# Ten of sixteen embedding chunks placed between the attention's steps

## The diff under test

- The two blocks become one. `FRONT` = 6 chunks are embedded ahead of the attention. Chunk u of the other ten has its stages at fixed places of the attention's steps, counted in quarters of a step from `first_quarter(u)`; chunks are `PACE` = 18 steps apart.
- A late chunk uses a single PSUM bank, `psE`, for all of its matmuls in turn; q and k pass through it in halves.
- The maximum of 1024 keys becomes two of 512 keys, each in one bank, in a ring of three banks (`MRING`; two until the first chunks have left). DVE joins the two by `min` of the negated values once per 8 steps. A step now has four such units in place of two of 1024.
- POOL takes the addition of the cluster bias of late chunks and the two subtractions of the split for all chunks but the first two.
- The first maxima are scored in slots 6 to 8, when half of the first sequence's terms at a time is loaded.
- Loads of a sequence's terms are spread over the steps of the sequence before; rings `EMBS` go from 6 to 5 and `STORED` from 3 to 2.

```diff
-EMBS = 6
-STORED = 3
+EMBS = 5
+STORED = 2
-MRING = 2
+FRONT = 6
+BY_DVE = 2
+PACE = 18
+SLOTS_A = max(FRONT + 4, 9)
+SRING, MRING, PRING = 3, 3, 4
+MFIRST = 2
+MAX_SLOTS = {(6, 0): (0, 6), (6, 1): (6, 14), (7, 0): (14, 20), (7, 1): (20, 30), (8, 0): (30, 38), (8, 1): (38, 48)}
...
+def first_quarter(u):
+    return GH * (0 + PACE * (u - FRONT))
...
+    psS = [ps(f"psS{i}") for i in range(SRING)]
+    psM = [ps(f"psM{i}") for i in range(MRING)]
+    psO = ps("psO")
+    psE = ps("psE")
...
+        @block.tensor
+            def score_maximum(n):
+                e, unit, half_keys = max_place(n)
+                batch, buf, gb, half, _ = place(e * SET)
...
+                if max_before[n]:
+                    pe.wait_ge(max_free, max_before[n])
...
+                for q in range(P // HP):
+                    last = nc.tensor.matmul(psM[max_bank[n]][q * HP:(q + 1) * HP, :],
+                                            qs[buf][0:DATA_ROWS, half, hh, at + q * HP:at + (q + 1) * HP],
+                                            ks[buf][0:DATA_ROWS, hh, half_keys * BANK:(half_keys + 1) * BANK], start=True, stop=True)
+                last.then_inc(max_scored, 1)
...
+            def embed_late(q):
+                for u in range(FRONT, CHUNKS):
+                    k = q - first_quarter(u)
+                    if k == 16:
+                        transpose_exp(u)
+                    if k == 22:
+                        coarse(u)
+                    if k == 43:
+                        transpose_silu(u)
+                    if k == 49:
+                        project_qk(u, 0)
+                    if k == 60:
+                        project_qk(u, 1)
+                    if k == 75:
+                        project_v(u)
+                    if k == 81:
+                        transpose_qk(u, 0)
+                    if k == 82:
+                        transpose_qk(u, 1)
...
+            for step in range(STEPS):
+                ahead = (step + LEAD) * M_STEP
+                for h in range(GH):
+                    score(step, h)
+                    if ahead < STEPS * M_STEP:
+                        score_maximum(ahead + h)
+                    embed_late(step * GH + h)
+                    if h == 1 and step:
+                        add_values(step - 1)
...
+        @block.scalar
+            def embed_late(q):
+                for u in range(FRONT, CHUNKS):
+                    k = q - first_quarter(u)
+                    if k == 9:
+                        exponentials(u, (0, 1))
+                    if k == 10:
+                        exponentials(u, (2, 3))
+                    if k == 19:
+                        copy_exp_t(u)
+                    if k == 36:
+                        norm_front(u, (0, 1))
+                    if k == 37:
+                        norm_front(u, (2, 3))
+                    if k == 39:
+                        tanh(u)
+                    if k == 43:
+                        copy_silu_t(u)
+                    if k == 75:
+                        copy_v(u)
+                    if k == 81:
+                        scale_qk(u, 0)
+                    if k == 89:
+                        round_full(u, 0)
+                    if k == 85:
+                        scale_qk(u, 1)
+                    if k == 91:
+                        round_full(u, 1)
+                    if k == 99:
+                        round_rest(u, 0)
+                    if k == 105:
+                        round_rest(u, 1)
...
+        @block.vector
+            def find_max(n):
+                e, unit, half_keys = max_place(n)
+                dve.wait_ge(max_scored, n + 1)
+                nc.vector.tensor_reduce(neg_max[e % 2][:, half_keys, unit:unit + 1], psM[max_bank[n]][:, :],
+                                        AX.X, ALU.max, negate=True).then_inc(max_free, 1)
+            def join_maxima(e):
+                dve.wait_ge(max_free, (e + 1) * M_SET)
+                nc.vector.tensor_tensor(both_max[e % 2][:, :], neg_max[e % 2][:, 0, :], neg_max[e % 2][:, 1, :],
+                                        ALU.min).then_inc(max_joined, 1)
...
+            def embed_late(q):
+                for u in range(FRONT, CHUNKS):
+                    k = q - first_quarter(u)
+                    if k == 4:
+                        peak(u)
+                    if k == 22:
+                        invert_sum(u)
+                        coarse_half(u)
+                    if k == 23:
+                        stats_front(u, (0, 1))
+                    if k == 30:
+                        stats_front(u, (2, 3))
+                    if k == 31:
+                        aggregate_front(u)
+                    if k == 40:
+                        silu(u)
+                    if k == 49:
+                        stats_back(u, 0)
+                    if k == 49:
+                        aggregate_back(u, 0)
+                    if k == 54:
+                        norm_back(u, 0)
+                    if k == 60:
+                        stats_back(u, 1)
+                    if k == 66:
+                        aggregate_back(u, 1)
+                    if k == 72:
+                        norm_back(u, 1)
...
+            for step in range(STEPS):
+                ahead = (step + LEAD) * M_STEP
+                for h in range(GH):
+                    if ahead < STEPS * M_STEP:
+                        find_max(ahead + h)
+                        if (ahead + h) % M_SET == M_SET - 1:
+                            join_maxima((ahead + h) // M_SET)
+                    embed_late(step * GH + h)
```

More of the change, by code:

```diff
@@ L59 @@
 GROUP_LOADS = (HALVES + 1) * len(Q_TERMS)
+FIRST_LOADS = 2 * HALVES * len(Q_TERMS)
 LOAD_TURNS = ((0, 1, 4), (2, 3, 5))
@@ L62 @@
 BIAS_ROWS = (PARTS - 1) * HP + 1
-STEPS = HALVES * TOKT
-PAIR = 2 * GROUPS * STEPS
-LEAD = TOKT + 4
-MRING = 2
+SET = TOKT
+GROUP_STEPS = HALVES * SET
+BATCH_STEPS = GROUPS * GROUP_STEPS
+STEPS = BATCH * BATCH_STEPS
+PAIR = 2 * BATCH_STEPS
+PAIRS = BATCH // 2
+LAST = STEPS - PAIR
+LEAD = SET + 4
 HTILES = TOKT // HALVES
-M_STEP = MAXES // TOKT
+M_STEP = MAXES * HALVES // SET
+M_SET = MAXES * HALVES
 PLACES = PARTS
@@ L72 @@
 CHUNKS = ITERS * WAYS
-MAX_SLOT = 8
-SLOTS_A = MAX_SLOT + FIRST_UNITS // 2
+FRONT = 6
+BY_DVE = 2
+PACE = 18
+SLOTS_A = max(FRONT + 4, 9)
+SP_SLOTS = max(FRONT + 3, 8)
+SRING, MRING, PRING = 3, 3, 4
+MFIRST = 2
+HELD = 6
+MAX_SLOTS = {(6, 0): (0, 6), (6, 1): (6, 14), (7, 0): (14, 20), (7, 1): (20, 30), (8, 0): (30, 38), (8, 1): (38, 48)}
+SPLIT_SLOT = 8
+TURN_AFTER = 41
+SUM_ROWS = 2 * HEADS
+PIECE = SUM_ROWS * SEQ // P
 def build(nc, x_idx, table, cluster_b, coarse_w, w_q, b_q, w_k, b_k, w_v, b_v, g_q, be_q, g_k, be_k,
@@ L89, in keep @@
             return ctx.enter_context(nc.sbuf_tensor(name, shape, dt))
[L91 to L96, removed]
+        c = {}
         c["ident"] = keep("ident", [P, P])
@@ L118, in build @@
                       w_o, b_o, router_t, w1_t, b1_c, w2_t, b2)
[L120 to L141, removed]
+        run(nc, ctx, c, loads, x_idx, table, qk_parts, v_rows, h_rows, o_cols, inv_l, max_rows, out)
 def add_bias(nc, c, dst, first, width):
@@ L157, in in_pieces @@
     return rows.rearrange("r (s n) -> r s n", n=piece)
-def preset(engine, sem, n):
-    engine.sem_inc(sem, n)
 def setup(nc, ctx, c, cluster_b, coarse_w, w_q, b_q, w_k, b_k, w_v, b_v, g_q, be_q, g_k, be_k,
@@ L785, in load_terms @@
-def load_terms(sp, batch, g, terms, qk_parts, into, loaded):
+def load_terms(sp, batch, g, terms, qk_parts, qs, ks, loaded):
     heads = slice(g * GH, (g + 1) * GH)
@@ L794, in load_terms, with load_first_terms, part @@
         for half in range(HALVES):
-            sp.dma_start(into["qs"][r, half, heads, :], part(0, Q_TERMS[i])[:, :, half * BANK:(half + 1) * BANK]).then_inc(loaded, 16)
-        sp.dma_start(into["ks"][r, heads, :], part(1, K_TERMS[i])).then_inc(loaded, 16)
+            sp.dma_start(qs[r, half, heads, :], part(0, Q_TERMS[i])[:, :, half * BANK:(half + 1) * BANK]).then_inc(loaded, 16)
+        sp.dma_start(ks[r, heads, :], part(1, K_TERMS[i])).then_inc(loaded, 16)
+def load_first_terms(sp, half, qk_parts, qs, ks, loaded):
+    at = slice(half * BANK, (half + 1) * BANK)
+    def part(a, n):
+        return qk_parts[0, a, n].rearrange("(h d) n -> d h n", d=HD)[:, 0:GH, at]
+    for i in range(len(Q_TERMS)):
+        r = slice(i * HD, (i + 1) * HD)
+        sp.dma_start(qs[r, half, 0:GH, :], part(0, Q_TERMS[i])).then_inc(loaded, 16)
+        sp.dma_start(ks[r, 0:GH, at], part(1, K_TERMS[i])).then_inc(loaded, 16)
 def load_values(sp, batch, v_rows, vs, v_loaded):
@@ new lines, in place, with max_place, max_banks @@
+def place(step):
+    batch = step // BATCH_STEPS
+    return batch, batch % 2, step // GROUP_STEPS % GROUPS, step // SET % HALVES, step % SET
+def max_place(n):
+    if n < M_SET:
+        return 0, n % MAXES, n // MAXES
+    return n // M_SET, n % M_SET // HALVES, n % HALVES
+def max_banks():
+    bank, before, last = [], [], {}
```

(235 more changed lines are left out.)

2288 lines of the change are left out of this document (1108 added, 1180 removed).

## What the kernel has to compute

```python
# 1 embedding
fine = fine_embed_w[ids]; p = softmax(loc_to_cluster_w.T[ids] + b)
h = concat([fine, p @ coarse_embed_w], -1)
# 2 attention, 8 heads of 16
xn = ln(ln(h)); s = silu(xn)
q = ln(s @ w_q + b_q, g_q, be_q) * 128 ** -0.5
k = ln(s @ w_k + b_k, g_k, be_k); v = s @ w_v + b_v
o = softmax(q @ k.T) @ v                     # per head
h = h + silu(o) @ w_o + b_o
# 3 experts: top 2 of 64 with a capacity of 128, one shared FFN 128-512-128
x = ln(h); probs, idx = top_k(softmax(x @ router_w.T), 2)
h = h + sum_over_kept(probs * (gelu(x @ w1.T + b1) @ w2.T + b2))
```

## Baseline

| | |
|---|---|
| Median of 3 runs | 1060.98 us |
| The profiled execution's own time | 1062.4 us |
| Its span | 1060.6 us |
| PE busy | 981.8 us, 93% of the span |
| DVE busy | 908.1 us, 86% |
| ACT busy | 786.7 us, 74% |
| POOL busy | 182.5 us, 17% |
| Mean granted TensorE clock | 0.963 |

### Its profile

The page is one execution under the profiler, slowest core; times in us unless marked ns, Lnnn a source line. Parts: engine busy times, 40 slices in busy tenths (PEclk is TensorE's granted clock), DMA queues, the critical chain, the costliest instruction groups (busy, mean ns, idle before and its releaser), DMA issues.

```text
span 1060.6 us, 29186 instructions
## 1 busy us (share of the span) xinstructions
PE 981.8 (93%) x12048; PEld 513.7 (48%) x12048; DVE 908.1 (86%) x1805; ACT 786.7 (74%) x1489; POOL 182.5 (17%) x286
## 2 busy tenths in 40 slices
PE   2885888789999999999999999999999998999998
PEld 1663655434444444444444443444433433778776
DVE  3894999989999889999999999999999974998874
ACT  5784677468878888888888888888888777767763
POOL 5784674320000000000000000000000011011100
PEclk9986887779999999999999999999999999999999
DMA  3257683373422532343334314422320041362101
GB/s 83 92 178 129 152 222 115 118 121 64 83 43 47 91 54 43 74 67 54 64 55 71 64 47 62 76 54 44 64 56 13 17 132 51 110 195 91 41 21 41
DMA packets 80059, 84.64 MB, mean 80 GB/s; under 512 B 22129, under 2 KB 57270, under 8 KB 79926
## 3 DMA queue, kind: packets, MB, share of 16 engines
q1 hardware_dynamic: 77878, 78.57, 33.4%
q0 software_dynamic: 2048, 4.20, 1.8%
HBM read 48.13 MB, written 34.60 MB: 78 GB/s over the span
## 4 chain that ended last, share of the span: by engine, by line
PE 75%; DVE 3%; ACT 1%; issue 1%; POOL 0%; DVEq 0%; ACTq 0%
PE psS L1141 20%; PE psO L1155 20%; PE psM L1121 20%; PE psS L1216 5%; PE psS L1229 3%; PE psO L1229 2%; DVE b_neg_max L1410 2%; PE psM L1193 1%; PE psM L1174 1%; ACT prob L1358 1%; PE psM L1184 1%; PE psO L1174 1%; PE psO L147 0%; DVE out_sums L1402 0%; PE psM L147 0%
## 5 line engine op out<-in xcount | busy, mean ns | idle before, releaser
L1410 DVE TENSOR_REDUCE b_neg_max<-psM 128x1 f32<-128x1024 f32 x488 | 574.2, 1219 | 62.0 <-PE psM L1121 58.9
L1358 ACT ACTIVATE prob<-psS 128x512 f32<-128x512 f32 x1024 | 529.0, 603 | 127.0 <-PE psS L1141 127.0
L1141 PE MATMUL psS<-qs,ks 99*32 99x512 bf16 x4096 | 405.2, 382 | 8.9 <-ACT prob L1358 6.2
L1121 PE MATMUL psM<-ks,qs 96*32 96x512 bf16 x3904 | 390.4, 382 | 0.2
L1155 PE MATMUL psO<-prob,vs 128*17 128x512 f32 x2048 | 266.3, 592 | 0.2 <-ACT prob L1358 0.2
L1141 PEld LDWEIGHTS psS<-qs,ks 99*32 99x32 bf16 x4096 | 113.8, 96 | 194.2 <-ACT prob L1358 97.3
L1121 PEld LDWEIGHTS psM<-ks,qs 96*32 96x32 bf16 x3904 | 109.9, 97 | 146.1 <-DVE b_neg_max L1410 64.8
L965 POOL CAST mpart<-b_neg_max 128x16 bf16<-128x16 f32 x31 | 6.1, 198 | 603.0 <-DVE b_neg_max L1410 598.2
L1155 PEld LDWEIGHTS psO<-prob,vs 128*17 128x17 f32 x2048 | 59.2, 98 | 52.4 <-ACT prob L1358 1.1
L315 POOL DMA_INDIRECT emb<-in_table,idx_all x64 | 75.0, 1172 | 18.3 <-issue 17.1
L1332 ACT ACTIVATE prob<-psS,b_sb 128x512 f32<-128x512 f32 x64 | 43.9, 687 | 44.7 <-PE psS L1216 44.7
(11 more groups left out here) (142 smaller groups left out, 968.2 us busy)
## 6 DMA issues: line engine op xcount, KB each, us to landing
qk_parts<-qk_part SPq DMA_DIRECT2D x48, 256.0 KB, 2.8
qs<-qk_parts SPq DMA_DIRECT2D x192, 64.0 KB, 3.7
ks<-qk_parts SPq DMA_DIRECT2D x96, 128.0 KB, 4.4
o_cols<-ot SPq DMA_DIRECT2D x32, 256.0 KB, 2.9
v_rows<-vrow SPq DMA_DIRECT2D x16, 272.0 KB, 2.2
vs<-v_rows SPq DMA_DIRECT2D x8, 544.0 KB, 5.9
h_rows<-emb SPq DMA_DIRECT2D x16, 256.0 KB, 3.5
o_in<-o_cols SPq DMA_DIRECT2D x16, 256.0 KB
```

The costliest lines, as they stand in the source:

```text
L1121: last = nc.tensor.matmul(psM[count % MRING][q * HP:(q + 1) * HP, n, :], qs[buf][0:DATA_ROWS, half, hh, at + q * HP:at + (q + 1) * HP], ks ...
L1141: last = nc.tensor.matmul(psS[unit % SRING][q * HP:(q + 1) * HP, :], ks[buf][0:ROWS, GH * gb + hh, tile * P + q * HP:tile * P + (q + 1) * HP],
L1358: nc.scalar.activation(prob[step % PRING][:, hh, :], psS[unit % SRING][:, :], ACT.Exp).then_inc(score_free, 1)
L1410: nc.vector.tensor_reduce(neg_max[e % 2][:, unit:unit + 1], psM[count % MRING][:, :, :], AX.XY, ALU.max, negate=True).then_inc(max_free, 1)
```

## Forecast, written ahead of the run

It took TensorE to bound the steady attention, with DVE 91% busy, and the first 230 us to be poorly filled. Sum: 1061 - 112 (earlier start) + 96 (chunks 94, other steps 2) = 1045 us, range 1016 to 1082.

## Timing with the edit

Slower: a run takes 0.52% more time than it did.

The changed kernel takes 1066.68 us, the median of 9 runs (1063.85 to 1068.51), against 1060.98 us. The ratio is 1.0052, 95% interval [1.0042, 1.0063]: slower by half a per cent. The profiled execution's span is 1064.1 us against 1060.6.

The account below looks back on a forecast made before the run.

Parts of the forecast that it names:

- the start of the attention: End of the opening stretch: with ten chunks taken out, the attention starts at about 108 us against 220, 112 us less.
- the steps with chunks: Attention steps that take the ten late chunks: these chunks cost 94 us there.
- The way to a slower kernel that the forecast named: Attention steps with chunks: PE and DVE bursts add up, 61.5 us per 18 steps, 1093 us; slower had chance 0.27.
- The slots ahead of the attention: Three slots with 48 half maxima before the attention: DVE-bound at 13 to 15 us each, following six chunks begun by 60 us.
- The finish: Stretch behind the attention: unchanged, no time added or saved.
- The price of a chunk in the attention: Attention steps with a chunk: 18 steps take 56.5 us with waits, against 47.1 before.
- TensorE's own work for a chunk: PE's work on one embedded chunk: about 8 us in the first stretch, some 6.5 us at the full clock.
- Waits between the engines: 18 attention steps with a chunk: PE has 54 us of work, DVE 52 to 54; with waits 56.5 us.
- both engines stand at their limit there: 18 attention steps with a chunk: PE 54 us, DVE 52 to 54, joined by three banks, neither hiding the other's bursts.
- The cost of a 512-wide maximum: DVE's maximum over 512 keys in the attention: about 0.69 us alone, four a step 2.4 to 2.6 us.
- Back to back: DVE's 512-wide maxima following one another directly: 0.61 us each.
- the other two terms: Attention's start 112 us earlier, at about 108 us; ten chunks costing 94 us in the attention's steps.

## Review

### Why the prediction was wrong

The forecast was 1045 us and faster with a chance of 0.62; measured were 1066.68 us, slower by 0.52%. In the profiles the start of the attention gave 100 us where 112 were forecast, the steps with chunks took 98 us where 94 were, and 4 us more were lost in the last sets of eight steps, where the forecast had nothing.

**Main cause.** Ten chunks were moved into steps in which TensorE was already full. The attention starts 100.0 us earlier, 10.0 us a chunk, and its steps with chunks then take 98.0 us longer: 18 steps take 56.9 us in place of 47.2, or 9.7 us a chunk, and TensorE's own work for the chunk is 8.0 us of that. Gain and price all but cancel. That the kernel came out slower, and not a little faster, is due to the order of two engines' lists, which cost 14.2 us: with GpSimd's roots put ahead of its subtraction, and the loads of the expert part put back behind the small store of the maxima, the kernel took 1052.44 us (ratio 0.9919 to the kernel before). The way to a slower kernel that the forecast named, the bursts of TensorE and VectorE adding up to 61.5 us per 18 steps, did not come about.

**The slots ahead of the attention: forecast VectorE-bound, 13 to 15 us each, start at 108 us; measured 120.6.** This is the step that failed by the most, 12.6 us. VectorE was busy only 49.7 of the 65 us from 56 to 121 us. The forecast counted the two subtractions given to GpSimd as relief for VectorE and left out what they do to GpSimd's list, in which the first of them stands ahead of the gathers and the roots and waits for ScalarE: VectorE then waited 6.4 us and ScalarE 8.5 us for GpSimd's results, and the first of the three slots took 23.2 us. With the roots put first the slots took 15.3 to 15.6 us, VectorE was busy 88% of them, the attention started at 112.0 us and the kernel took 1058.85. Bound by VectorE was thus nearly right for that order, and wrong for the one that was built. Some 4 us are left: the first of these slots began at 64 us, not at the 60 read off the kernel before, and each took a little over 15.

**The finish: forecast unchanged, measured 4.3 us longer in the last three sets, or 6.8 against the run with the loads put back.** The forecast put this term at nothing and gave no reason; it says nothing of the order of the DMA queue. In the kernel before, the twelve loads of the expert part stood behind the placing of the maxima (store at 843.96 us, its reload at 845.38, first load at 847.45). In the changed one they stand ahead of it: the small store took 7.83 us to its reload, TensorE idled 4.49 us and came back at half its clock. With the loads put back behind the store that took 1.46 us, TensorE did not wait and the kernel took 1059.68 us, a shade under the kernel before (ratio 0.9987).

**The price of a chunk in the attention: forecast 56.5 us for 18 steps, measured 56.9.** Right in sum, in part by luck. TensorE's own work for a chunk was put at 6.5 us, by taking some 8 us a chunk from the first stretch of the kernel before and scaling it with the granted clock of 0.83; it measured 8.0 at the full clock, as the sum of its groups. The same sum gives 9.2 us in the kernel before, so the scaling was about right and the 8 us it began with were too few. Waits between the engines were then less than forecast. That both engines stand at their limit there, as the forecast had it, the runs show. With the projections of the late chunks cut to the bias (3.1 us of TensorE a chunk) the kernel took 1050.25 us, with VectorE's maxima over half the columns 1058.53, and with both 1033.8, 8.3 us better than the two savings added. TensorE's bursts add to the step in which they stand. VectorE's work is nearly hidden: in the steps behind the q and k projections it holds TensorE up by 0.7 and 0.4 us as soon as TensorE has less to do. With both cuts 18 steps still take 53.5 us where TensorE's work is 47.2 + 8.0 - 3.1 = 52.1. The rest wasn't settled; the steps that hold ScalarE's norms are still 0.9 us too long.

**What held.** The cost of a 512-wide maximum was forecast at 0.69 us alone; the changed kernel has 682 ns. Back to back the forecast had 0.61, which its rows don't give; measured were 632 ns (319.3 us for 505). In the six sets without a chunk four such maxima a step cost 1.3 us in 126: there they hardly matter. The Trainium skill, in "VectorE: DVE Perf Modes", "The TRN2 errata — SBUF-src ops pay a fixed extra latency per instruction", gives an operation a fixed cost beside that of its elements, for sources in PSUM too. The maxima read PSUM, and 682 ns for 512 and 1219 for 1024 agree, with 145 ns left for no elements.

The two orders account for 14.2 of the 21.7 us by which the forecast was off. Most of the rest lies in the other two terms: with both orders put right the attention started at 112.8 us, not at 108, and the steps with chunks took 98 us, not 94.

### What to carry to other kernels

Moving work out of a poorly filled stretch pays only as far as the stretch that takes it has room on the engine that binds it: compare the price per unit in both places (here 10.0 us gained against 9.7 paid) before the work is moved. When work is spread between steps, read every in-order list that it joins, those of GpSimd and of the DMA queue too: what is ready waits behind what isn't. A small transfer on the critical path belongs ahead of bulk loads of the same queue.

### What the runs showed of the hardware that was not expected

- A small store of placed maxima took 7.83 us from its issue to that of the reload that depends on it with twelve bulk loads issued ahead on the same queue, and 1.46 us without.
- After 4.49 us without a matmul TensorE came back slower: four concurrent 512-column bf16 matmuls took 0.62 to 0.64 us in place of 0.40, at a granted clock of 0.50 from 853 to 859 us. Moving the loads gave back 6.8 us in the last three sets, more than the idle time itself.
- GpSimd's power took 1.68 to 1.99 us for 8 elements a partition and 1.01 for 4, and its subtraction of 512 f32 elements 1.16 us; VectorE's took 0.68.
- TensorE's work for a chunk fell about as the clock rose: as the sum of its groups, 9.2 us at the mean clock of 0.83 in the first stretch of the kernel before, and 8.0 at the full clock between the attention's steps; one of the 256-column matmuls of q and k took 521 and 378 ns.
